# Output rows, two norms, the router and eight GELU experts in one block by chunks of 512 tokens

## What was changed

The eight blocks become one, `last_part`, with one instruction stream for each engine. The expert loop runs over chunks outside and experts inside. The first chunk's norms, router and bias rows are issued between the output rows of tiles 5 to 15; those of the next chunk are issued during experts 0 to 7 of the present one (`beside`, `ahead`). The weights come in during the output rows over two staging buffers, all LO parts on GpSimd. The second product uses two PSUM banks for four row tiles, where it had four. The output is stored by chunks. The loops over experts are written out.

The functions within `last_part` that are not shown do for four tiles what the blocks of before did for sixteen: `turn`, `mix` (the two halves of `causal_output` on TensorE), `turn_z`, `route`, `bias_rows`, `moments`, `scales`, `gain`, `gain_shift`, `centre`, `add_bias`, `halves`.

```diff
+def last_part(nc, k, a, o, wout, spare, spare16, spare32, out):
...
+        ph = s.banks("hid_ps", FC)
+        py = s.banks("down_ps", 2)
+        ps = s.banks("side_ps", 2)
...
+        stage = [spare[:].rearrange("p a t -> p (a t)").bitcast(F32), s.sb("weight_stage", [P, 2048], F32)[:]]
...
+        jobs = [(a["L0_ffn_rW"].rearrange("(c p) e -> p c e", p=P), wr[:, HI], wr[:, LO])] + gelu_weight_jobs(a, w1, w2)
...
+                for n, (src, _, _) in enumerate(jobs):
+                    if n >= 2:
+                        sp.wait_ge(w_lo, n - 1)
+                    sp.dma_start(staged(n), src).then_inc(w_loaded[n % 2], 16)
+                rows = out.rearrange("b (t p) h -> p (b t) h", p=P)
+                for c in range(TC):
+                    sp.wait_ge(down_free, 4 * E * (c + 1))
+                    sp.dma_start(rows[:, tiles(c), :], k.x[:, tiles(c), :]).then_inc(stored, 16)
...
+                def turn_w(c):
+                    pe.wait_ge(w_ready, c + 1)
+                    for j in range(4):
+                        last = nc.tensor.transpose(ps[0:E, 1, j * P:(j + 1) * P], W[:, 0:E, 4 * c + j], k.ident32[:])
+                    last.then_inc(wt_turned, 1)
...
+                def hidden(n):
+                    c, e = n // E, n % E
+                    if n == 0:
+                        pe.wait_ge(w_lo, NJ)
+                        pe.wait_ge(o_lo, 2 * TT)
+                    if e == 0:
+                        pe.wait_ge(z_lo, 2 * c + 2)
+                    for f in range(FC):
+                        if n:
+                            pe.wait_ge(full_ready, FC * (n - 1) + f + 1)
...
+                        last.then_inc(hid_ready, 1)
+                def down(n):
+                    e = n % E
+                    pe.wait_ge(hi_ready, FC * (n + 1))
+                    pe.wait_ge(lo_ready, FC * (n + 1))
+                    for j in range(4):
+                        if j % 2 == 0:
+                            if n:
+                                pe.wait_ge(down_free, 4 * (n - 1) + j + 2)
+                            else:
+                                pe.wait_ge(y_copied, TT)
+                        i = 0
+                        for f in range(FC):
...
+                pe.wait_ge(small_loaded, 96)
+                nc.tensor.transpose(ps[:, 0, 0:E * FC], b1rows[:], k.ident32[0:E * FC, 0:E * FC]).then_inc(b1_turned, 1)
                 turn(0)
+                beside = {9: turn_z, 11: route, 13: turn_w, 14: bias_rows}
                 for t in range(TT):
                     if t + 1 < TT:
                         turn(t + 1)
+                    mix(t)
+                    if t in beside:
+                        beside[t](0)
+                beside = {4: turn_z, 5: route, 6: turn_w, 7: bias_rows}
+                hidden(0)
+                for n in range(N):
+                    if n + 1 < N:
+                        hidden(n + 1)
+                    down(n)
+                    if n % E in beside and n // E + 1 < TC:
+                        beside[n % E](n // E + 1)
...
+                def weight(n):
+                    act.wait_ge(w_loaded[n % 2], 16 * (n // 2 + 1))
+                    nc.scalar.copy(jobs[n][1], staged(n)).then_inc(w_hi, 1)
...
+                def root(q):
+                    act.wait_ge(with_eps, q + 1)
+                    nc.scalar.activation(std[:], std[:], ACT.Sqrt).then_inc(rooted, 1)
+                def normal(q):
+                    act.wait_ge(factors, q + 1)
+                    if q % 2:
+                        act.wait_ge(x_added, q // 2 + 1)
+                    for i in range(4):
+                        row = k.acc[:, 4 * (q // 2) + i, :]
+                        nc.scalar.activation(row, row, ACT.Identity, bias=off[:, i:i + 1],
+                                             scale=inv[:, i:i + 1]).then_inc(normed, 1)
...
+                def exp(c):
+                    act.wait_ge(centred, c + 1)
+                    nc.scalar.activation(L[:], L[:], ACT.Exp).then_inc(exps, 1)
...
+                for t in range(TT):
+                    o_part(t)
+                    if t in after:
+                        weight(after[t])
+                    if t == 5:
+                        root(0)
+                    elif t == 6:
+                        normal(0)
+                    elif t == 7:
+                        root(1)
+                    elif t == 8:
+                        normal(1)
+                    elif t == 10:
+                        z_part(0)
+                    elif t == 12:
+                        exp(0)
+                    elif t == 14:
+                        w_part(0)
+                act.wait_ge(b1_done, 1)
+                gelu(0)
+                for n in range(N):
+                    c, e = n // E, n % E
+                    ahead = c + 1 < TC
+                    if ahead and e == 5:
+                        z_part(c + 1)
+                    elif ahead and e == 6:
+                        exp(c + 1)
+                    elif ahead and e == 7:
+                        w_part(c + 1)
+                    if n + 1 < N:
+                        gelu(n + 1)
+                    if ahead and e in (0, 2):
+                        root(2 * (c + 1) + e // 2)
+                    elif ahead and e in (1, 3):
+                        normal(2 * (c + 1) + e // 2)
...
+                def add(c):
+                    pool.wait_ge(gained, c + 1)
+                    nc.gpsimd.tensor_tensor(k.x[:, tiles(c), :], k.x[:, tiles(c), :], k.acc[:, tiles(c), :],
+                                            ALU.add).then_inc(x_added, 1)
+                pool.memset(ones32[:], 1.0).then_inc(ones_ready, 1)
+                for n, (_, hi, lo) in enumerate(jobs):
+                    pool.wait_ge(w_hi, n + 1)
+                    nc.gpsimd.tensor_tensor(lo, staged(n), hi, ALU.subtract).then_inc(w_lo, 1)
+                    if n == 5:
+                        add(0)
+                for n in range(N):
+                    for f in range(FC):
+                        pool.wait_ge(hi_ready, FC * n + f + 1)
+                        nc.gpsimd.tensor_tensor(parts[:, n % 2, LO, f, :], full[:, n % 2, f, :],
+                                                parts[:, n % 2, HI, f, :], ALU.subtract).then_inc(lo_ready, 1)
...
+                def choose(c):
+                    dve.wait_ge(exps, c + 1)
+                    link(nc.vector.tensor_reduce(col[:, 1, :], L[:], X, ALU.add))
+                    link(nc.vector.reciprocal(col[:, 2, :], col[:, 1, :]))
...
+                    nc.vector.tensor_tensor(W[:, :, tiles(c)].rearrange("p e t -> p t e"), pm[:], each(2),
+                                            ALU.mult).then_inc(w_ready, 1)
...
+                def weigh(n):
+                    c, e = n // E, n % E
+                    if e == 0:
+                        dve.wait_ge(w_ready, c + 1)
+                        dve.wait_ge(b2_added, 2 * c + 2)
+                    for j in range(4):
+                        t = 4 * c + j
+                        dve.wait_ge(down_ready, 2 * n + j // 2 + 1)
+                        nc.vector.scalar_tensor_tensor(out=k.x[:, t, :], in0=py[:, j // 2, (j % 2) * H:(j % 2 + 1) * H],
+                                                       scalar=W[:, e, t:t + 1], in1=k.x[:, t, :],
+                                                       op0=ALU.mult, op1=ALU.add).then_inc(down_free, 1)
...
+                        first_moments(0)
+                    elif t == 6:
+                        scales(0)
+                    elif t == 7:
+                        gain(0)
+                    elif t == 8:
+                        scales(1)
+                    elif t == 9:
+                        gain_shift(0)
+                    elif t == 11:
+                        z_part(0)
+                    elif t == 12:
+                        centre(0)
+                    elif t == 13:
+                        choose(0)
+                    elif t == 15:
+                        w_part(0)
+                y_row(TT - 1)
+                add_bias(0)
+                halves(0)
+                for n in range(N):
+                    c, e = n // E, n % E
+                    ahead = c + 1 < TC
+                    if ahead and e == 6:
+                        centre(c + 1)
+                    if n + 1 < N:
+                        halves(n + 1)
+                    if e == 0 and c:
+                        add_bias(c)
+                    if ahead:
+                        if e == 0:
+                            first_moments(c + 1)
+                        elif e in (1, 3):
+                            scales(2 * (c + 1) + e // 2)
+                        elif e == 2:
+                            gain(c + 1)
+                        elif e == 4:
+                            gain_shift(c + 1)
+                        elif e == 5:
+                            z_part(c + 1)
+                        elif e == 6:
```

(207 more changed lines are left out.)

264 lines of the change are left out of this document (95 added, 169 removed).

## What the kernel has to compute

```python
# end of the causal attention: out is 2 x 1024 x 1024
return ln(out @ Wout, g_out)                      # rows of 256

# last block, added to x
z = _layernorm(x, ln_g, ln_b)                     # x here is what ln(out @ Wout) returned
probs = softmax(z @ rW + rb)                      # 8 experts
topv, topi = top_k(probs, 2)
mask = sum(one_hot(topi, 8) * topv[..., None], axis=-2)
w = mask / maximum(mask.sum(-1, keepdims=True), 1e-8)
hid = gelu(einsum('bth,ehf->btef', z, W1) + b1)   # 8 x 256 x 512
outs = einsum('btef,efh->bteh', hid, W2) + b2     # 8 x 512 x 256
return residual + x + sum(outs * w[..., None], axis=2)
```

## Baseline

| what | value |
|---|---|
| median of 3 runs | 2179.36 us (2178.75 to 2181.2) |
| profiled execution, its own time | 2175.91 us |
| span of that execution | 2174.2 us |
| mean granted TensorE clock | 0.926 |
| PE busy over the span | 1817.7 us (84%) |
| DVE / ACT / POOL busy over the span | 1515.8 (70%) / 1204.7 (55%) / 1160.2 (53%) us |
| last expert product ends | 2165.49 us |
| end of span | 2174.2 us |

### Its profile

How to read it: one execution, slowest core, us unless ns; L and a number is a source line. 1 busy time by engine, 2 the same in 40 slices (tenths; PEclk the granted TensorE clock), 3 DMA queues, 4 the chain that set the end, 5 groups by cost and what they waited for, 6 DMA issues and landing times. The chain is left out here.

```text
span 2174.2 us, 82513 instructions
## 1 busy us (share of the span) xinstructions
PE 1817.7 (84%) x34824; PEld 1481.0 (68%) x34824; DVE 1515.8 (70%) x2883; ACT 1204.7 (55%) x2137; POOL 1160.2 (53%) x1009
## 2 busy tenths in 40 slices
PE   4998749999999999999722877999999517999998
PEld 3555449999999999999621555777778514666665
DVE  5776648887788888778545886999996684444444
ACT  3223317777677777777524666888885441232222
POOL 1222218888788888878510345777773121444443
PEclk8999859999999999999867988999999856999999
DMA  3000370000000000000110242111110220000001
GB/s 112 0 0 1 108 89 14 16 12 12 12 11 12 19 12 12 4 5 5 46 56 11 52 99 83 43 58 39 58 39 2 80 82 1 1 0 0 0 0 39
DMA packets 95582, 67.56 MB, mean 31 GB/s; under 512 B 63976, under 2 KB 84120, under 8 KB 95304
## 3 DMA queue, kind: packets, MB, share of 16 engines
q1 hardware_dynamic: 94372, 61.72, 10.5%
q10 hardware_dynamic: 932, 1.66, 0.6%
HBM read 47.95 MB, written 14.75 MB: 29 GB/s over the span
## 5 line engine op out<-in xcount | busy, mean ns | idle before, releaser
L1162 POOL TENSOR_TENSOR rel_probs<-rel_prob_full,rel_probs 128x512 f16<-128x512 f32 x512 | 626.6, 1253 | 179.7 <-ACT rel_prob_full L1147 141.4
L1201 DVE TENSOR_TENSOR rel_top<-rel_max_ps,rel_top 128x512 f16<-128x512 f32 x458 | 312.4, 682 | 150.2 <-PE rel_max_ps L1027 150.0
L1144 ACT ACTIVATE rel_probs<-rel_score_ps 128x512 f16<-128x512 f32 x448 | 267.7, 598 | 195.7 <-PE rel_score_ps L1027 189.6
L1147 ACT ACTIVATE rel_prob_full<-rel_score_ps 128x512 f32<-128x512 f32 x512 | 304.0, 594 | 2.0 <-PE rel_score_ps L1027 0.8
L1945 POOL TENSOR_TENSOR heads_probs<-heads_prob_full,heads_probs 128x512 f16<-128x512 f32 (+3 forms) x256 | 248.4, 992 | 104.3 <-DVE heads_probs L1978 63.9
L1027 PE MATMUL rel_score_ps<-rel_step_q_rel,RS 97*128 97x32 f16 x8192 | 286.3, 177 | 0.1
L2281 POOL TENSOR_TENSOR gelu_parts<-gelu_full,gelu_parts 128x512 f16<-128x512 f32 x128 | 148.3, 1159 | 232.2 <-DVE gelu_parts L2297 232.2
L1019 PE MATMUL rel_max_ps<-rel_step_q_key,KT 96*128 96x64 f16 x4192 | 211.3, 194 | 43.6 <-DVE rel_step_q_rel L1188 39.4
L1027 PEld LDWEIGHTS rel_score_ps<-rel_step_q_rel,RS 97*128 97x128 f16 x8192 | 247.4, 96 | 0.3 <-issue 0.2
L1972 DVE TENSOR_TENSOR heads_biased<-heads_ps,heads_toeplitz 128x512 f32<-128x512 f32 (+3 forms) x384 | 197.9, 542 | 42.6 <-PE heads_ps L1864 41.3
L1027 PE MATMUL rel_max_ps<-rel_step_q_rel,RS 96*128 96x64 f16 x4192 | 212.4, 195 | 6.1 <-issue 6.1
(11 more groups left out here) (346 smaller groups left out, 3525.2 us busy)
## 6 DMA issues: line engine op xcount, KB each, us to landing
unit_queries<-causal_QT SPq DMA_DIRECT2D x16, 512.0 KB, 4.0
heads_toeplitz<-bias_tables SPq DMA_DIRECT2D x16, 512.0 KB, 4.1
heads_q<-unit_queries SPq DMA_DIRECT2D x32, 256.0 KB, 4.3
Q<-query_parts SPq DMA_DIRECT2D x96, 64.0 KB, 3.0
ln_out_weight_stage<-in_L_ffn_W SPq DMA_DIRECT2D x4, 1024.0 KB, 11.3
ln_ffn_weight_stage<-in_L_ffn_W SPq DMA_DIRECT2D x4, 1024.0 KB, 11.5
x_rows<-in_x SPq DMA_DIRECT2D x4, 512.0 KB, 5.6
query_parts<-proj_parts SPq DMA_DIRECT2D x2, 1024.0 KB, 5.1
```

The costliest lines, as they stand in the source:

```text
L1144: nc.scalar.activation(probs[:, HI, rt, :, q * LB:(q + 1) * LB], pz[:, rt % 2, :].rearrange("p (h l) -> p h l", l=LB), ACT.Exp)
L1147: nc.scalar.activation(full[:, rt % 4, :], pz[:, rt % 2, :], ACT.Exp).then_inc(full_ready, 1)
L1162: nc.gpsimd.tensor_tensor(probs[:, LO, rt, :, q * LB:(q + 1) * LB], full[:, rt % 4, :].rearrange("p (h l) -> p h l", l=LB), probs[:, HI, r ...
L1201: nc.vector.tensor_tensor(top[:, u % 2, :], pm[:, rt % 2, :], top[:, u % 2, :], ALU.max).then_inc(raw_free, 1)
```

## Timing with the edit

Faster: a run takes 3.3% less time than it did.

The changed kernel takes 2108.95 us (median of 4 runs, 2104.14 to 2111.24) where the kernel before takes 2180.03 us (median of 4): a ratio of 0.9671, interval 0.9652 to 0.9691. That is 71 us less; the forecast was 2117 us, 62 us less than the 2179.36 us known then.

What follows compares the result with a forecast made beforehand. TensorE sets the end in output rows and experts, with 114.2 us between them. Taking those off, then plus 26, plus 21, plus 9 and minus 4, gives minus 62 us: 2117 us, range 2094 to 2146.

Steps and rivals of the forecast that it cites:

- 114.2 us leave the path: Between output rows and experts: 114.2 us of norms, weight staging, router and biases, TensorE almost idle, come off the path.
- the weights come in over two buffers, ScalarE queues behind them, plus 26 us: Output rows: they queue on ScalarE behind waits for weight pieces; the stage takes 84 us instead of 57.7, plus 26.
- side work of three chunks costs TensorE 21 us: Experts: TensorE's router and bias work of three chunks takes 14.6 us and the turns 6 more, plus 21 us.
- TensorE waits 3 us for the router weights, three times: Experts: router weights follow a long VectorE chain; TensorE waits at expert 6 of three chunks, 3 us each, plus 9.
- minus 4 for the store: End of the kernel: only the last chunk's store stays behind the end, minus 4 us.
- The opposite case: Experts: side work delays halves and second product, losing 5.2 us in each of 24 passes, 2234 us; slower: chance 0.03.

## Afterwards

### Why the prediction was right, and which of its terms were not

**The main cause.** The kernel is 71 us faster because TensorE no longer stands still between the output rows and the experts. Before, 114.2 us lay there, and it was idle in 82.5 of them; now the expert products follow the last output product at once. Both overlaps are needed, and each was taken away alone: with the weights fetched only after the output rows the kernel takes 2144.7 us, 35.7 more than the changed kernel, with a wait of 50.3 us in front of the experts; with the norms, router and biases of three chunks between the experts of two chunks it takes 2182.2 us, 73 more, about 28 us for each chunk, and nothing is left of the gain. What the first chunk's norms and router among the output rows are worth by themselves was not tested alone.

**The step "114.2 us leave the path"** was right: the first expert product starts 2.6 us after the start of the last output product.

**The step "the weights come in over two buffers, ScalarE queues behind them, plus 26 us"** had the size and not the mechanism. The output rows grew by 19.8 us and their start moved by 6.5, 26.3 together. But the weights are the smaller part of that. With the eight pieces fetched only after the output rows, these took 70.2 us instead of 77.5, so the weights beside them cost 7.3 us. ScalarE waited 0.2 us in all for weights: a piece lands in about 5.3 us with at most two on their way, where I had read 8.1 from a stretch in which four were.

The other 12.5 us are the first chunk's norms, router and bias rows, which the forecast put at nothing in this stage but for one addition on GpSimd. TensorE's own share of them is about 5.6 us, and ScalarE's output rows queue behind a norm's statistics (7.6 us in two waits), not behind weights. That chain is longer because VectorE stands behind GpSimd's subtractions: an addition that takes 1.21 us alone took 4.97, and with GpSimd's instructions cut in four 2.06. Yet this was not worth much: with the instructions cut the output rows took 75.6 us, and TensorE's waits in them came to 9.9 us as before, since other waits took the place of the shortened ones. TensorE's clock also fell after its waits (granted 0.65 and 0.72 in two stretches of 4 and 6 us).

The 6.5 us at the start are a wait of TensorE's first instruction of the block for six small loads, which put the first turn 8.5 us behind the attention's last matmul instead of 2.0. With that wait moved behind the third output tile the first turn came after 1.96 us, but the output rows then took 81.9 us. That the sum came out is luck: the weights cost less than forecast, and what the forecast left out made up for it.

**The step "side work of three chunks costs TensorE 21 us"** was too large: it is 15.5 us (three times 1.06 for the turns of z, 2.10 for the router, 0.60 for the turn of its weights and 1.41 for the bias rows). I took prices from a stretch of the kernel before in which the mean granted clock was 0.56 (1.00 is the higher of TensorE's two levels, 2.4 GHz, and 0.50 the lower, 1.2 GHz). The two groups that it was worked out from, priced at 14.6 us, took 9.0. The twelve bias matmuls of a chunk take 1.41 us in the experts, where the granted clock is 1.00, and 2.74 us at 0.50 in the kernel with the side work between two chunks, where they follow TensorE's standstill. With that and the faster start of the first pass (10.36 us for two products where it was 12.96) the experts took 14.5 us more, where the forecast had 30 with the waits of the next step.

**The step "TensorE waits 3 us for the router weights, three times"** was wrong: it waited 0.7 us in all. The chain from the last GELU to the weights takes 5.4 us, and TensorE is busy with a second product of 5.24 us meanwhile.

**The step "minus 4 for the store"** was right: 4.5 us.

**What offset the rest.** From the attention's end the kernel gained 78 us (518.6 to 440.7), where the forecast's terms came to 62; the 16 us between them are the experts' 14.5 in place of 30. The whole came to only 72 in these two profiles (71 by the medians) because the code ahead of the change, which is the same, took 1661.7 us in the changed kernel's profile and 1655.6 in the one of before. In four further kernels with the same code up to there it took 1657.3 to 1659.3. Whether that is spread or something the change does to the earlier part was not tested; some 6 us, 0.3% of the time, stay open there, so the forecast's closeness to the total owes something to them too.

**The opposite case**, half a pass lost in each of 24 passes with side work, did not come: the passes beside side work show no wait of TensorE but that 0.7 us. The side work on VectorE, ScalarE and GpSimd fits in the time that they had spare.

### What to carry to other kernels

Where a busy engine stands still between two of its stages, cut the stage between into pieces and issue them beside the work on another piece. What it costs then is the busy engine's own share, and the waits where the small steps are not ready in time: 0.7 us in the experts, where they had a whole chunk's time, and 9.9 us in the output rows, where they had eleven tiles. Take the price of that share from rows at the clock that it will have there: the same matmuls were nearly twice as long where TensorE had just stood still. Before paying for one wait at a stage's head, see what else lands there: both waits that were shortened gave way to others, a weight piece's landing among them.

### What the runs showed of the hardware

Three VectorE instructions on data in SBUF stood behind a running GpSimd instruction until that had ended, whatever their own length: 2.06 us for 4 elements a partition, 1.47 us for 32 and 4.97 us for 1024, which take 0.17, 0.19 and 1.21 us alone. With GpSimd's instruction cut to a quarter the last took 2.06 us. It goes the other way too: the GpSimd subtraction that began 1.1 us before the end of the 4.97 us addition took 5.06 us instead of 4.08. The Trainium skill, SBUF — State Buffer, section "SBUF: two separate sides", describes an exclusive lock on a shared pair of ports, which GpSimd instructions and VectorE instructions with two SBUF inputs or in a two-port mode hold for the whole instruction; the trace agrees, in the 4.97 us that became 2.06. Other VectorE instructions on SBUF were not held: norm statistics in the same stretch, under the same GpSimd instruction as the first of the three, ran at their usual 0.35 us each (1.41 us for four), and a reduction of 32 elements a partition, under the same one as the second, at its usual 0.19 us.

TensorE's granted clock can dip in a stretch without a wait. In the kernel with the wait for the small loads moved behind the third output tile, two of the experts' first products of 24 matmuls took 6.99 us at a granted clock of 0.75, where the same product in the changed kernel takes 5.30 at 1.00; in the kernel with GpSimd's subtractions cut in four it was one. Ahead of them TensorE had done the router's short matmuls in all three kernels. What decides between the two was not found.
